# Two routed feed-forward stages around a token scan: a shorter search round, the even accumulator read back whole, DRAM rows ordered by partition, inputs loaded in another order

**Profile.** How to read it: one execution, slowest core, us unless ns; L and a number is a source line. 1 busy time by engine, 2 the same in 40 slices (tenths; PEclk the granted TensorE clock), 3 DMA queues, 4 the chain that set the end, 5 groups by cost and what they waited for, 6 DMA issues and landing times.

```text
span 349.1 us, 5410 instructions
## 1 busy us (share of the span) xinstructions
PE 217.7 (62%) x1746; PEld 167.0 (48%) x1746; DVE 211.7 (61%) x740; ACT 151.4 (43%) x341; POOL 121.4 (35%) x128
## 2 busy tenths in 40 slices
PE   0740033999500798999999999998610318998000
PEld 0740032899400346666666666667600207997000
DVE  1758874224227927888888888898467761333053
ACT  1034412443300387777787777753144133342000
POOL 2299606778842000000000000000491047788702
PEclk9995555899955599999999999998555557999555
DMA  6794941223356000000000000000022002224583
GB/s 187 241 396 129 352 189 43 58 54 39 31 91 179 1 2 0 2 2 0 2 2 2 0 2 2 2 0 3 0 64 65 0 24 55 58 39 38 72 214 111
DMA packets 26342, 24.01 MB, mean 69 GB/s; under 512 B 3152, under 2 KB 23376, under 8 KB 25808
## 3 DMA queue, kind: packets, MB, share of 16 engines
q1 hardware_dynamic: 20720, 15.19, 14.2%
q0 software_dynamic: 5312, 8.52, 11.4%
q10 hardware_dynamic: 288, 0.00, 0.0%
HBM read 14.14 MB, written 9.57 MB: 68 GB/s over the span
## 4 chain that ended last, share of the span: by engine, by line
PE 48%; DVE 17%; POOL 10%; DMA 8%; issue 7%; ACT 7%; SPq 0%; DVEq 0%; ACTq 0%; POOLq 0%
POOL acc L478 9%; PE quad L1135 6%; PE bank L1191 6%; PE quad L1174 5%; PE quad L1088 5%; PE pair L1174 5%; PE quad L1138 4%; ACT signs L540 4%; PE pair L1002 4%; PE pair L1102 3%; DMA acc<-y_gated,token_i 2%; DMA acc_sb<-acc 2%; PE quad L1035 2%; DMA router_sb<-in_router_wt 2%; DVE xres L856 2%
## 5 line engine op out<-in xcount | busy, mean ns | idle before, releaser
L442 POOL COPY prob_wide<-normed 128x512 f32<-128x512 f32 x2 | 1.3, 661 | 137.8 <-DVE normed L707 137.8
L478 POOL DMA_INDIRECT acc<-y_gated,token_i x32 | 45.3, 1415 | 9.8 <-issue 9.1
L564 ACT ACTIVATE hidden<-quad,weights 128x256 f32<-128x256 f32 x64 | 26.8, 470 | 42.2 <-PE quad L1088 41.8
L466 POOL DMA_INDIRECT taken<-rows,token_i x32 | 30.5, 953 | 42.0 <-DVE token_i L816 32.8
L1088 PE MATMUL quad<-taken_t,weights 128*128 128x256 f32 x128 | 34.4, 416 | 1.8 <-DVE taken_t L827 1.8
L1102 PEld LDWEIGHTS pair<-weights,hidden 128*128 128x128 f32 x256 | 30.8, 192 | 0.7
L1102 PE MATMUL pair<-weights,hidden 128*128 128x128 f32 x256 | 30.8, 275 | 0.0
L856 DVE SCALAR_TENSOR_TENSOR xres<-acc_sb,gate_sum,xres 128x128 f32<-128x128 f32 x48 | 14.5, 367 | 25.7 <-DMA acc_sb<-acc 22.7
L835 DVE TENSOR_TENSOR y_sum<-pair,fc_bias 128x256 f32<-128x256 f32 x16 | 6.8, 425 | 37.0 <-PE pair L1102 37.0
L1088 PEld LDWEIGHTS quad<-taken_t,weights 128*128 128x128 f32 x128 | 25.4, 209 | 6.5 <-DVE taken_t L827 3.3
L540 ACT ACTIVATE signs<-quad,cand_neg 128x1024 bf16<-128x1024 f32 x14 | 15.6, 1113 | 23.9 <-DVE cand_neg L731 17.4
(11 more groups left out here) (164 smaller groups left out, 457.0 us busy)
## 6 DMA issues: line engine op xcount, KB each, us to landing
weights<-in_blob SPq DMA_DIRECT2D x8, 514.0 KB, 8.9
acc<-acc_sb POOLq DMA_DIRECT2D x4, 1024.0 KB, 8.1
acc_sb<-acc SPq DMA_DIRECT2D x16, 256.0 KB, 4.1
rows<-normed SPq DMA_DIRECT2D x4, 544.0 KB, 3.4
tok_t<-in_x_t SPq DMA_DIRECT2D x4, 256.0 KB, 5.8
xres<-in_x SPq DMA_DIRECT2D x4, 256.0 KB, 6.5
out<-xres SPq DMA_DIRECT2D x4, 256.0 KB, 3.4
fc_bias<-in_fc_b SPq DMA_DIRECT2D x1, 512.0 KB, 5.8
```

The lines of the kernel that those rows point to most:

```text
L466: nc.gpsimd.indirect_dma_start(out=taken[:, e, c, :], out_offset=None, in_=rows_dram[k], in_offset=bass.IndirectOffsetOnAxis(ap=token_i[:, ...
L478: nc.gpsimd.indirect_dma_start(out=acc_dram[k][e % 2], out_offset=bass.IndirectOffsetOnAxis(ap=token_i[:, n:n + 1], axis=0), in_=y_gated[: ...
L564: ins = nc.scalar.activation(hidden[:, e % 2, ft, :], quad[:, 2 * (e % 2) + half, t * CAP:(t + 1) * CAP], ACT.Gelu, bias=weights[:, e, FF ...
```

**Old kernel.**

| what | before |
|---|---|
| time, median of 3 runs | 349.36 us (348.25 to 349.8) |
| time of the profiled execution | 350.9 us |
| span of the profiled execution | 349.1 us |
| mean granted TensorE clock in it | 0.797 of full |
| busy: PE / DVE / ACT / GpSimd | 62% / 61% / 43% / 35% |
| mean DMA rate | 69 GB/s |

**Computes.**

```python
def ffn(x, norm_weight, router_w, router_b, fc1_w, fc1_b, fc2_w, fc2_b):   # T=2048 tokens, e=8 experts
    cap = T // e                                                            # 256
    xn = x_flat * rsqrt(mean(x_flat**2) + 1e-5) * norm_weight
    probs = softmax(xn @ router_w.T + router_b)
    gates, idx = jax.lax.top_k(probs.T, cap)          # each expert takes its 256 best tokens
    ye = gelu(xn[idx] @ fc1_w.T + fc1_b) @ fc2_w.T + fc2_b                  # hidden size 512
    out = zeros.at[idx].add(ye * gates)
    gate_sums = zeros.at[idx].add(gates)
    return out / maximum(gate_sums, 1e-9)

x = x + 0.5 * ffn(layernorm(x))
x = x + attn(layernorm(x))      # q, v = x @ W; 9 doubling steps over tokens, each
                                # sin/cos of a product, a product and a division by the row maximum; (q*v) @ proj_W
x = x + 0.5 * ffn(layernorm(x))
return x
```

**Patch.**

- In the radix round ACT makes the scaled negative of the candidate itself, its signed sum goes to DVE without the step that turned it into a count, and DVE compares it with a sum of its own. The matmul's matrix leaves out each expert's first candidate, so its result is the digit itself; candidates are built in float arithmetic from it in one operation, into one of two PSUM banks in turn. For the last two rounds the integer form is kept.
- Even-accumulator read-backs of all four batches are issued when the even experts have landed. GpSimd's sums are gone; DVE adds both accumulators for every batch. In the second stage DVE adds the even one of all four batches ahead; in the first, of batches 0 and 1 ahead, of 2 and 3 after the first half has been normalised.
- The DRAM rows and accumulators are in the order partition, tile (row 16p + t for the token on partition p of tile t), so that a partition's tiles of a batch are contiguous; token indices follow. x is handed over by the host in that order too.
- Router weights and the norm's weight come as one tensor, first on SyncE's queue; then the four loads of x, then the four of the transposed x, with semaphores of their own.

The core of the diff (declarations, names of semaphores and the argument list are left out):

```diff
@@ -76,7 +76,9 @@
     f[:, at["parity"]] = (e % 2)[:, None] == np.arange(2)[None]
     f[:, at["right"]] = 0.5 * np.pi
     f[:, at["third"]] = (p % NF)[:, None] == np.arange(3)[None]
-    f[:, at["base"]] = (g * P)[:, None] * f[:, at["parity"]]
+    f[:, at["base"]] = g[:, None] * f[:, at["parity"]]
+    f[:, at["step"]] = g[:, None] * 2.0 ** np.array(SHIFTS)[None]
+    f[:, at["later"]] = (g > 0)[:, None]
     i = np.zeros((P, 2 * DIGITS + 1 + LOW), np.int32)
     for d, s in enumerate(SHIFTS):
         i[:, d] = g << s
...
@@ -136,8 +138,8 @@
         mv = sb("mv", [P, TILES, 2])
         newton = sb("newton", [P, 4, TILES])
         shift_by = sb("shift_by", [P, TILES])
-        norm_col = sb("norm_col", [P, 1])
-        router_sb = sb("router_sb", [P, EXPERTS])
+        router_sb = sb("router_sb", [P, EXPERTS + 1])
+        norm_col = router_sb[:, EXPERTS:EXPERTS + 1]
         router_n = sb("router_n", [P, EXPERTS])
         router_c = sb("router_c", [P, EXPERTS])
         mean_of = sb("mean_of", [P, P])
...
@@ -328,17 +332,19 @@
             return 16 + 16 * CT * experts
         block = ctx.enter_context(nc.Block())
-        x_tiles = x.rearrange("b (t p) c -> p (b t) c", p=P)
+        x_tiles = x.rearrange("p (g c) -> p g c", c=C)
         out_tiles = out.rearrange("b (t p) c -> p (b t) c", p=P)
         blob_e = blob.rearrange("(e p) n -> e p n", p=P)
         @block.sync
         def _(sp):
+            sp.dma_start(router_sb[:, :], router_wt).then_inc(s_router, 16)
             for b in range(BATCHES):
                 tiles = slice(b * TPB, (b + 1) * TPB)
-                sp.dma_start(tok_t[:, b, :], x_t[:, b * SEQ:(b + 1) * SEQ]).then_inc(s_x[b], 16)
                 sp.dma_start(xres[:, tiles, :], x_tiles[:, tiles, :]).then_inc(s_x[b], 16)
+            for b in range(BATCHES):
+                sp.dma_start(tok_t[:, b, :], x_t[:, b * SEQ:(b + 1) * SEQ]).then_inc(s_xt[b], 16)
             sp.dma_start(cf[:, :], const_f).then_inc(s_const, 16)
             sp.dma_start(ci[:, :], const_i).then_inc(s_const, 16)
             sp.dma_start(router_bias[:, :], router_b.rearrange("(a e) -> a e", a=1).to_broadcast([P, EXPERTS]))\
...
@@ -363,7 +369,7 @@
                     tiles = slice(half * TILES // 2, (half + 1) * TILES // 2)
                     sp.wait_ge(f["prob"], 1)
                     sp.wait_ge(f["normed"], half + 1)
-                    sp.dma_start(rows_dram[k].rearrange("(t p) n -> p t n", p=P)[:, tiles, :], normed[:, tiles, :])\
+                    sp.dma_start(rows_dram[k].rearrange("(p t) n -> p t n", p=P)[:, tiles, :], normed[:, tiles, :])\
                       .then_inc(f["rows"], 16)
                 if k == 0:
                     sp.dma_start(fc2_bias[:, :, :].rearrange("p e c -> p (e c)"),
...
@@ -375,19 +381,16 @@
                 def read_back(par, b):
                     tiles = slice(b * TPB, (b + 1) * TPB)
                     sp.dma_start(acc_sb[:, par, tiles, :],
-                                 acc_dram[k][par].rearrange("(t p) c -> p t c", p=P)[:, tiles, :])\
+                                 acc_dram[k][par].rearrange("(p t) c -> p t c", p=P)[:, tiles, :])\
                       .then_inc(s_back[par][b], 16)
                 sp.wait_ge(f["acc0"], acc_done(EXPERTS // 2))
-                read_back(0, 0)
-                read_back(0, 1)
+                for b in range(BATCHES):
+                    read_back(0, b)
                 sp.wait_ge(f["acc1"], acc_done(EXPERTS // 2))
-                read_back(1, 0)
-                read_back(1, 1)
-                for b in (2, 3):
-                    read_back(0, b)
+                for b in range(BATCHES):
                     read_back(1, b)
             for b in range(BATCHES):
                 tiles = slice(b * TPB, (b + 1) * TPB)
...
@@ -491,19 +494,10 @@
                 for e in range(EXPERTS):
                     scatter(f, k, e)
-                for b in (2, 3):
-                    tiles = slice(b * TPB, (b + 1) * TPB)
-                    pool.wait_ge(s_back[0][b], 16 * (k + 1))
-                    pool.wait_ge(s_back[1][b], 16 * (k + 1))
-                    nc.gpsimd.tensor_tensor(acc_sb[:, 1, tiles, :], acc_sb[:, 0, tiles, :], acc_sb[:, 1, tiles, :],
-                                            ALU.add).then_inc(f["summed"], 1)
-
         @block.scalar
         def _(act):
             chain = Chain(act, s_act)
-            act.dma_start(norm_col[:, :], norm_w.rearrange("(p a) -> p a", a=1)).then_inc(s_router, 16)
-            act.dma_start(router_sb[:, :], router_wt).then_inc(s_router, 16)
             def normalise_odd(b, ready):
...
@@ -536,12 +530,12 @@
                 act.wait_ge(f["cand_ps"], BATCHES)
                 for d in range(DIGITS):
-                    act.wait_ge(f["cand_neg"], d + 1)
-                    chain.link(nc.scalar.activation(
+                    act.wait_ge(f["cand"], d + 1)
+                    chain.link(nc.scalar.activation(cand_neg[:, :], cand[:, :].bitcast(F32), ACT.Copy,
+                                                    scale=-SIGN_SCALE))
+                    nc.scalar.activation(
                         signs[:, :], quad[:, :, :].rearrange("p a b -> p (a b)")[:, own_tiles * P:TOKENS], ACT.Sign,
-                        bias=cand_neg[:, 0:1], scale=SIGN_SCALE, accum_out=sign_sum[:, :]))
-                    nc.scalar.activation(needed[:, :], sign_sum[:, :], ACT.Copy, scale=-0.5,
-                                         bias=float(CAP - SIGN_TILES * P / 2)).then_inc(f["needed"], 1)
+                        bias=cand_neg[:, 0:1], scale=SIGN_SCALE, accum_out=sign_sum[:, :]).then_inc(f["signed"], 1)
                 act.wait_ge(f["prob_ps"], 1)
                 nc.scalar.activation(prob_t[:, :], bank[0][:, 0:P], ACT.Copy).then_inc(f["prob_t"], 1)
...
@@ -722,37 +716,43 @@
                 softmax(k)
-                link(nc.vector.memset(prefix[:, :], 0))
+                chain.mark(nc.vector.memset(found[:, :], 0.0))
+                nc.vector.tensor_copy(cand[:, :], ci[:, 0:1]).then_inc(f["cand"], 1)
                 dve.wait_ge(f["cand_ps"], own_tiles // TPB)
-
-                link(nc.vector.tensor_tensor(cand[:, :], prefix[:, :], ci[:, 0:1], ALU.bitwise_or))
                 for d in range(DIGITS):
-                    nc.vector.tensor_scalar(cand_neg[:, :], cand[:, :].bitcast(F32), -SIGN_SCALE, None, ALU.mult)\
-                        .then_inc(f["cand_neg"], 1)
-                    chain.mark(nc.vector.tensor_scalar(
+                    dve.wait_ge(f["cand"], d + 1)
+                    link(nc.vector.tensor_scalar(
                         compared[:, :], quad[:, :, :].rearrange("p a b -> p (a b)")[:, 0:own_tiles * P],
                         cand[:, :].bitcast(F32), None, ALU.is_ge, ALU.add, accum_out=passing[:, :]))
+                    link(nc.vector.tensor_scalar(passing_more[:, :], passing[:, :],
+                                                 float(SIGN_TILES * P / 2 - CAP), None, ALU.add))
+                    dve.wait_ge(f["signed"], d + 1)
+                    nc.vector.scalar_tensor_tensor(enough[:, :], sign_sum[:, :], -0.5, passing_more[:, :],
+                                                   ALU.mult, ALU.is_le).then_inc(f["enough"], 1)
+
                     if d:
-
-                        chain.mark(nc.vector.scalar_tensor_tensor(
-                            prefix[:, :], digit[:, :], ci[:, DIGITS + d - 1:DIGITS + d], prefix[:, :],
+                        link(nc.vector.scalar_tensor_tensor(
+                            found[:, :], bank[3 - 2 * (d % 2)][:, 0:1], float(2 ** SHIFTS[d - 1]),
+                            found[:, :], ALU.mult, ALU.add))
+                    if d < DIGITS - 2:
+                        link(nc.vector.tensor_tensor(cand_from[:, :], found[:, :], const("step")[:, d + 1:d + 2],
+                                                     ALU.add))
+                    dve.wait_ge(f["digit_ps"], d + 1)
+                    count = bank[1 + 2 * (d % 2)][:, 0:1]
+                    if d < DIGITS - 2:
+                        nc.vector.scalar_tensor_tensor(cand[:, :], count, float(2 ** SHIFTS[d]), cand_from[:, :],
+                                                       ALU.mult, ALU.add).then_inc(f["cand"], 1)
+                    elif d < DIGITS - 1:
+                        link(nc.vector.scalar_tensor_tensor(prefix[:, :], count, float(2 ** SHIFTS[d]), found[:, :],
+                                                            ALU.mult, ALU.add))
+                        nc.vector.tensor_tensor(cand[:, :], prefix[:, :], ci[:, d + 1:d + 2], ALU.bitwise_or)\
+                            .then_inc(f["cand"], 1)
+                    else:
+                        link(nc.vector.tensor_copy(digit[:, :], count))
+                        link(nc.vector.scalar_tensor_tensor(
+                            prefix[:, :], digit[:, :], ci[:, DIGITS + d:DIGITS + d + 1], prefix[:, :],
                             ALU.logical_shift_left, ALU.bitwise_or))
```

(75 more changed lines are left out.)

**Outcome.** Change in run time: -0.46%.

The changed kernel takes 347.64 us (median of 13 runs, 344.92 to 348.84) against 349.28 us for the kernel before (13 runs, 347.64 to 349.97). The ratio is 0.9954 with a 95% interval of 0.9936 to 0.9972, so the change gains 1.6 us. The forecast was 8.4.

The account below looks back on a forecast made before the run. Chains of small dependent steps, not an engine's throughput, were taken to bound the time where the change acts. Terms -5.5 - 2.9 + 0.7 - 0.7 = -8.4 us took 349.4 to 341.0 us, range 338.0 to 344.5.

Parts of the forecast that it names:

- The radix round: In both searches: a round at 2.40 us, 0.45 less, 6.3 us over 14 rounds, taken as 5.5 us gained.
- The end of the kernel: Final adds behind the odd experts: DVE's last adds end about 341.6 instead of 344.55, 2.9 us less.
- The first read-back: First stage: about 1.6 us of DVE stretching comes back, 2.3 us of even adds come earlier; 0.7 us lost.
- The start: Router product on PE can begin once router and transposed x are there, now behind x; 0.7 us gained.
- The rival: 64 indirect transfers, rows 16 apart, hold GpSimd 0.15 us longer each: about 9.6 us more, 350.6 us; slower given 0.02.

**Why the prediction was wrong.**

The main cause of the outcome: the even read-backs share the 16 DMA engines with the last scatters, which the kernel must wait for, and the change put twice as many of them in flight and made their pieces four times as large. In the traces that held up the last scatter of each stage by 2.0 and 2.3 us, against 5.3 us that the shorter radix round gained. In timed runs the larger pieces cost 1.2%, about 4 us, where the round gained 4.5. Eight traces show how the two parts act together. From its issue to its landing the last scatter takes, in the first / second stage,

| even transfers in flight | 512-byte pieces | 2 KB pieces |
|---|---|---|
| two | 4.19 / 4.09 us (kernel before) | 4.26 / 4.36 us (the change with two even reads put back behind the odd ones) |
| | 3.96 / 3.97 (new round alone) | |
| four | 5.58 / 4.78 us (the change with the old row order) | 6.23 / 6.37 us (the change) |
| | 5.78 / 4.89 (the read-back part alone, old row order) | 6.17 / 6.27 (the change, second profile) |
| | 4.91 / 5.07 (the change's row order in 512-byte pieces) | |

With two transfers the size hardly matters; with four it does. Among the three kernels with four transfers of 512-byte pieces the first stage still differs by up to 0.9 us, which stays unexplained. In timed runs the new radix round alone gives a ratio to the kernel before of 0.9871, the whole change 0.9954 and again 0.9935, the whole change with the old row order 0.9853, and the whole change with its row order but 512-byte pieces 0.9813 (0.9783 to 0.9844, from three executions, beside the 0.9935 with 0.9906 to 0.9963 on the same chip). The profiles of these last two differ by 3.2 us in the stretches of the two read-backs, 2.5 us of it in the two landings.

The number of transfers shows in the landings and not in the timed runs. With two of the four even reads of each stage put back behind the odd ones the kernel's ratio was 0.9929 (0.9902 to 0.9956), which cannot be told from that of the whole change.

The Trainium skill, page "DMA: Bandwidth & Descriptors", section "Queues, rings and completion order", says that each DMA engine takes turns between its queues, a whole packet at a time. The landings are compatible with this: the scatters are on GpSimd's queue and the read-backs on SyncE's, and with four reads in flight larger pieces on the latter made the former later (6.27 us against 5.07 in the second stage). How an engine takes turns is not seen in these traces.

Point by point:

- **The radix round, forecast 5.5 us less by 0.45 us a round.** Right. The traces have 2.1 us less in the first search and 3.2 us in the second, 5.3 together, and the new round alone gained 4.5 us in timed runs (interval 3.1 to 5.9). A round became 0.41 us shorter on average in the first search and 0.50 us in the second.
- **The end of the kernel, forecast 2.9 us less by counting transfers and DVE's adds behind the odd experts.** This step failed. It took the time at which the odd experts have landed as given, though the change issues more reads while they land. Behind the landing the count of adds was right: the last add ends 8.1 us after it, where it ended 11.2 us after it before, 3.1 us less. But the landing itself came 2.3 us later, so from the last scatter's issue to the last add the trace has 14.43 us where it had 15.25, 0.8 us less.
- **The first read-back, forecast 0.7 us lost.** The same step failed here, and this is the larger miss. The mechanism that was named is there: without GpSimd's sums the root steps of 0.17 us no longer take up to 1.22, and the extra even adds delay the second half. From the first odd add to the scan's first product of waves this costs 0.92 us, near the 0.7. But in front of it the scatter lands 2.0 us later and the odd read-back takes 0.5 us more. From the last scatter to the scan the first stage takes 36.02 us where it took 32.57: 3.45 us lost. In the second profile of the same kernel 4.7 us are lost: the extra adds leave PE idle for 3.67 us there, and the products behind that pause run partly at the lower granted clock; from the first odd add to the scan that profile has 27.97 us where the kernel before has 25.55. This cost was not in the forecast either.
- **The start, forecast 0.7 us gained.** Missed, but small. The router arrives early, and the product then waits for the transposed x, which now stands behind x in the queue: it starts at 8.69 us instead of 8.46. It starts at 8.02 to 9.03 us in the five traces with the new loads and at 7.92 to 8.46 in the three with the old ones. No run had this part alone.
- **The rival, each of the 64 indirect transfers holding GpSimd 0.15 us longer because of rows 16 apart.** Not seen. From the last bits of a search to the last scatter's issue all traces have 56.1 to 56.2 us, old order or new. The kernel still ended nearer to the 350.6 us of this rival than to the 341.0 forecast, for another reason.

The sum closes roughly: 4.5 us gained by the round; nothing by the read-back part alone (ratio 1.0003, interval 0.9981 to 1.0025: later landings and DVE's extra adds against GpSimd's sums gone and a shorter end); nothing that can be seen by the new loads, since the whole change with the old row order (0.9853, interval 0.9824 to 0.9883) is as fast as the round alone (0.9871); some 3 to 4 us lost by the 2 KB pieces. That leaves about 1, and 1.6 to 2.3 us were measured.

Two things stay open. One is why the kernel with two even reads put back was not faster, though its last scatters landed 2 us earlier in each stage. The other is why the last output transfer ends sooner. From the last add to the end of the span it takes 2.7 us in all six traces without GpSimd's sums, and 4.55 and 4.0 us in the two with them. No run tried this by itself.

**What to carry to other kernels.**

When a change issues reads earlier, ask what else is in flight at that moment and whether the kernel waits for it: a transfer that is "free" because nobody waits for it yet can hold up the one that everybody waits for. Count bytes in flight and also the size of the pieces; packing rows so that pieces grow fourfold made the contended moment worse, although fewer packets were moved (14934 in the whole profile, 26342 before). And sum the gains only from an event that the change leaves where it is; here the estimates for both read-backs hung on a landing time that the change itself moved.

**What was unexpected in the hardware.**

Adding work in front of a matmul cost more than its own time in some executions. Between the two halves of the first read-back PE now waits for DVE's extra adds. In the second profiled execution of the whole change it had been idle for 3.67 us, and its next products took longer, with the granted clock falling. Its timeline, and its windows (us, busy time of PE, PEld, DVE, ACT, POOL, then granted clock, DMA share, GB/s):

```profile
125.55 1.86 PE L988 MATMUL bank<-cf,normed 128*128 128x128 f32 x8 [3.67 <-DVE normed L666]
```

```profile
124.00:126.00 2.00, 0.45 (x4) 0.42 (x4) 1.46 (x7) 1.47 (x4) 0.00 (x0) 1.00 0.00 0
126.00:128.00 2.00, 1.86 (x10) 1.19 (x10) 0.00 (x0) 2.00 (x5) 0.00 (x0) 0.55 0.00 0
```

The first profiled execution of the same kernel, with a shorter pause:

```profile
125.60 1.40 PE L988 MATMUL bank<-cf,normed 128*128 128x128 f32 x8 [2.60 <-DVE normed L666]
```

The clock went from 1.00 to 0.55 of full in the stretch behind the longer pause, that is partly at the lower level of 1.2 GHz, and stayed at 1.00 in the execution with the shorter one. The same eight transposes took 1.86 us instead of 1.40, and the scan began at 135.16 instead of 133.70. The kernel before had PE idle for 0.16 us there. This is 1.5 us that a sum of durations does not have.

The other traces with the extra adds fall in line. With PE idle for 2.69 us (two even reads put back) the clock stayed at 1.00. With 3.70 us (old row order) and 4.22 us (512-byte pieces) the eight transposes took 1.85 and 1.94 us. With 3.08 us (read-back part alone) they took 1.40, and the clock fell just behind them, to 0.59 from 127 to 129 us. From the first odd add to the scan the two traces without a fall have 26.47 us and the four with one 27.5 to 28.1. That the pause brings the fall is read from this order; no run took the pause out alone.

In the kernel before GpSimd's sum also stretched DVE's steps beside it, up to 1.22 us for one of 0.17; with the sums gone all root steps of the first half took 0.17 or 0.18 us. The Trainium skill, page "SBUF — State Buffer", section "SBUF: two separate sides", names a port pair that the two engines hold one at a time; the trace shows the stretching and its end, not the port.
